# Another split of the last row sums in a graph layer, and one addition for the last tile's parts

**Profile.** The page is one execution under the profiler, slowest core; times in us unless marked ns, Lnnn a source line. Parts: engine busy times, 40 slices in busy tenths (PEclk is TensorE's granted clock), DMA queues, the critical chain, the costliest instruction groups (busy, mean ns, idle before and its releaser), DMA issues.

```text
span 159.5 us, 1266 instructions; the slowest of 8 cores (154.0 to 159.5 us)
## 1 busy us (share of the span) xinstructions
PE 109.4 (69%) x290; PEld 47.6 (30%) x290; DVE 113.7 (71%) x359; ACT 88.0 (55%) x120; POOL 47.3 (30%) x43
## 2 busy tenths in 40 slices
PE   0003999999903075759999179599999960999440
PEld 0000121121103031315455035254554410477330
DVE  0899978980998384999996337438989617594863
ACT  8993000000867493969985357931968716836530
POOL 8992000770214222217744022022144700000000
PEclk9999999999996559999999858999999998699998
DMA  5999999999999999987999999999999999841003
GB/s 171 253 283 318 306 353 329 330 337 320 347 327 323 345 319 327 358 292 249 268 305 314 306 336 358 332 336 336 345 318 341 344 322 334 282 190 76 7 0 131
DMA packets 6137, 45.74 MB, mean 287 GB/s; under 512 B 2236, under 2 KB 2237, under 8 KB 3063
## 3 DMA queue, kind: packets, MB, share of 16 engines
q0 software_dynamic: 4256, 35.18, 65.7%
q1 hardware_dynamic: 1874, 10.49, 21.1%
HBM read 71.83 MB, written 0.52 MB: 454 GB/s over the span
## 4 chain that ended last, share of the span: by engine, by line
DMA 60%; DVE 13%; ACT 12%; issue 6%; PE 2%; POOL 2%; SPq 2%; POOLq 0%; DVEq 0%
DMA slots<-table,fetch 32%; DMA slots<-last,fetch 14%; DMA adjT<-columns 14%; ACT slots L264 8%; ACT g L285 2%; DVE slots L367 2%; SPq L206 1%; PE z_ps L608 1%; POOL slots L241 1%; DVE own_rows L590 1%; DVE stats L381 1%; DVE g L373 1%; DVE own_rows L593 1%; POOL slots L245 1%; DVE z_sb L526 1%
## 5 line engine op out<-in xcount | busy, mean ns | idle before, releaser
L264 ACT ACTIVATE slots<-slots 128x2176 f32<-128x2176 f32 (+3 forms) x30 | 56.6, 1886 | 47.4 <-DMA slots<-table,fetch 44.9
L608 PE MATMUL z_ps<-adjT,g 128*128 128x512 f32 x96 | 48.5, 650 | 21.2 <-ACT g L285 21.2
L241 POOL DMA_INDIRECT slots<-table,fetch x24 | 28.0, 1166 | 70.4 <-ACT slots L264 33.4
L599 PE MATMUL deg_ps<-adjT,ones 128*1 128x512 f32 x64 | 29.8, 629 | 14.4 <-DMA adjT<-columns 14.4
L367 DVE SCALAR_TENSOR_TENSOR slots<-slots 128x960 f32<-128x960 f32 (+3 forms) x30 | 32.5, 1082 | 1.7 <-DMA slots<-direct_rows,fetch 1.6
L608 PEld LDWEIGHTS z_ps<-adjT,g 128*128 128x128 f32 x96 | 19.1, 208 | 44.7 <-ACT g L285 25.9
L381 DVE BATCH_NORM_STATS2 stats<-slots 128x6 f32<-128x256 f32 x24 | 10.2, 423 | 18.6 <-DMA slots<-table,fetch 18.5
L358 DVE TENSOR_REDUCE most<-adjT 128x4 f32<-128x2048 f32 x7 | 16.0, 2280 | 1.4 <-DMA adjT<-columns 1.3
L599 PEld LDWEIGHTS deg_ps<-adjT,ones 128*1 128x1 f32 x64 | 5.5, 87 | 37.7 <-issue 37.7
L285 ACT ACTIVATE g<-g,c 128x256 f32<-128x256 f32 x24 | 10.8, 498 | 5.1 <-DVE c L409 5.1
L259 ACT ACTIVATE slots<-ones 128x4352 f32<-128x4352 f32 x3 | 11.2, 3813 | 0.0
(11 more groups left out here) (80 smaller groups left out, 104.2 us busy)
## 6 DMA issues: line engine op xcount, KB each, us to landing
adjT<-columns SPq DMA_DIRECT2D x7, 1024.0 KB, 19.0
adjT<-own_columns SPq DMA_DIRECT2D x1, 1024.0 KB, 8.9
xs<-x_own SPq DMA_DIRECT2D x1, 512.0 KB, 3.8
direct<-x_direct SPq DMA_DIRECT2D x1, 512.0 KB, 5.9
w_sb<-weights SPq DMA_DIRECT2D x1, 512.0 KB
out<-own_rows SPq DMA_DIRECT2D x2, 256.0 KB, 2.1
slots<-table,fetch POOLq DMA_INDIRECT x24, 19.3
slots<-direct_rows,fetch POOLq DMA_INDIRECT x3, 21.4
```

The lines of the kernel that those rows point to most:

```text
L241: nc.gpsimd.indirect_dma_start(out=slots[:, t % RING, :], out_offset=None, in_=table[:, :], in_offset=at, bounds_check=DIRECT[0] * P - 1, ...
L264: nc.scalar.activation(cols, cols, ACT.Copy, accum_out=sum_act[:, at:at + 1]).then_inc(act_summed, 1)
L599: ins = pe.matmul(colsum_ps, ones[:, 0:1], adjT[:, t, :], start=(first and t == t0), stop=(last and t == t1 - 1))
L608: ins = pe.matmul(z_ps[:, half, k, :], g[:, t % BUFS, k * P:(k + 1) * P], adjT[:, t, :], start=first, stop=last)
```

**Old kernel.**

| what | value |
|---|---|
| time, median of 3 runs | 160.62 us (159.19 to 160.76) |
| span of the profiled execution, slowest core | 159.5 us (core 2) |
| spans of the 8 cores | 154.0 to 159.5 us |
| TensorE (PE) busy | 109.4 us, 69% |
| VectorE (DVE) busy | 113.7 us, 71% |
| ScalarE (ACT) busy | 88.0 us, 55% |
| GpSimd (POOL) busy | 47.3 us, 30% |
| DMA moved | 45.74 MB, mean 287 GB/s |
| chain that ended last, by engine | DMA 60%, DVE 13%, ACT 12% |

**Computes.**

```python
h = relu(layernorm(x))
A = adj + eye(4096)
deg = A.sum(axis=1)
dinv = where(deg > 0, rsqrt(deg), 0)
A = A * dinv[:, None] * dinv[None, :]
hw = concatenate([h[:2048] @ weightr, h[2048:] @ weightd])
return x + leaky_relu(A @ hw + bias, 0.01)
```

**Patch.** In tiles 24 to 26 ScalarE sums 1536 columns of each row instead of 2176, and VectorE the other 2560. Of the last tile's parts ScalarE sums 1280, 768 and 384 columns instead of 1024, 640 and 256. The six partial sums of the last tile go into a buffer of seven columns, whose first column GpSimd sets to 1.0 (the self loop) at the start; one reduction replaces the three additions that followed the parts.

```diff
-DIRECT_ACT_COLS = 2176
-LAST_ACT = [1024, 640, 256]
+DIRECT_ACT_COLS = 1536
+LAST_ACT = [1280, 768, 384]
...
+        last_sums = sb("last_sums", [P, 1 + 2 * len(LAST_PARTS)])
...
             nc.gpsimd.memset(ones[:], 1.0)
+            nc.gpsimd.memset(last_sums[:, 0:1], 1.0)
...
             def sum_last(n):
                 act.wait_ge(got_last[n], 16)
                 a = LAST_PARTS[n][0]
-                sum_columns(LAST, a, a + LAST_ACT[n], LAST + n)
+                sum_columns(LAST, a, a + LAST_ACT[n], last_sums[:, 1 + n:2 + n])
...
             def sum_last(n):
                 dve.wait_ge(got_last[n], 16)
                 a, b = LAST_PARTS[n]
-                sum_columns(LAST, a + LAST_ACT[n], b, LAST + n)
-
-            def add_last_sums(n):
-                s = slice(LAST, LAST + 1)
-                dve.wait_ge(act_summed, LAST + n + 1)
+                parts = len(LAST_PARTS)
+                sum_columns(LAST, a + LAST_ACT[n], b, last_sums[:, 1 + parts + n:2 + parts + n])
+
+            def add_last_sums():
+                dve.wait_ge(act_summed, LAST + len(LAST_PARTS))
                 dve.wait_ge(dve_step, steps[0])
-                step(nc.vector.scalar_tensor_tensor(out=degree[:, s], in0=sum_dve[:, LAST + n:LAST + n + 1],
-                                                    scalar=degree[:, s], in1=sum_act[:, LAST + n:LAST + n + 1],
-                                                    op0=ALU.add, op1=ALU.add))
+                step(nc.vector.tensor_reduce(degree[:, LAST:LAST + 1], last_sums[:], AX_X, ALU.add))
...
             sum_last(0)
             scale_direct(2)
-            add_direct_sums(LAST)
             sum_last(1)
-            add_last_sums(1)
             sum_last(2)
-            add_last_sums(2)
+            add_last_sums()
             invert_direct(LAST)
             scale_direct(3)
```

More of the change, by code:

```diff
@@ L111, in build_program @@
         spread = sb("spread", [P, OTHERS])
-        sum_act = sb("sum_act", [P, OTHERS + 2])
-        sum_dve = sb("sum_dve", [P, OTHERS + 2])
+        sum_act = sb("sum_act", [P, LAST])
+        sum_dve = sb("sum_dve", [P, LAST])
+        last_sums = sb("last_sums", [P, 1 + 2 * len(LAST_PARTS)])
         degree = sb("degree", [P, OTHERS])
@@ L260, in _, with sum_columns @@
                                      scale=0.0).then_inc(slot_cleared[s], 1)
-            def sum_columns(t, a, b, at):
+            def sum_columns(t, a, b, total):
                 cols = columns(t, a, b)
-                nc.scalar.activation(cols, cols, ACT.Copy, accum_out=sum_act[:, at:at + 1]).then_inc(act_summed, 1)
+                nc.scalar.activation(cols, cols, ACT.Copy, accum_out=total).then_inc(act_summed, 1)
             def sum_tile(t):
                 act.wait_ge(got[t % RING], arrived(t))
-                sum_columns(t, 0, ACT_COLS if t < DIRECT[0] else DIRECT_ACT_COLS, t)
+                sum_columns(t, 0, ACT_COLS if t < DIRECT[0] else DIRECT_ACT_COLS, sum_act[:, t:t + 1])
             def sum_last(n):
@@ L367, in sum_columns @@
                 return mark(nc.vector.scalar_tensor_tensor(out=left, in0=left, scalar=0.0, in1=right, op0=ALU.add,
-                                                           op1=ALU.add, accum_out=sum_dve[:, at:at + 1]))
+                                                           op1=ALU.add, accum_out=total))
             def rectify(t):
@@ L381, in take_tile @@
                 read = mark(nc.vector.bn_stats(stats[:, t, :], x_rows(t)))
-                sum_columns(t, ACT_COLS, N, t)
+                sum_columns(t, ACT_COLS, N, sum_dve[:, t:t + 1])
                 dve.wait_ge(dve_step, read)
@@ L433, in sum_direct @@
                 dve.wait_ge(got[t % RING], arrived(t))
-                sum_columns(t, DIRECT_ACT_COLS, N, t)
+                sum_columns(t, DIRECT_ACT_COLS, N, sum_dve[:, t:t + 1])
             def add_direct_sums(t):
```

**Estimate beforehand.** The prediction took the end to hang on the last gather's landing at 148.23 us and the sums up to the product at 150.98. The product moves to near 150.1; of 0.9 us, 0.8 off 160.6 gives 159.8 us, range 158.7 to 160.9.

**After the run.** Faster: a run takes 0.54% less time than it did.

The changed kernel takes 159.44 us (median of 22 runs), the kernel before 160.55 us in as many runs beside it. The ratio is 0.9946 with a 95% interval of 0.9923 to 0.9968: 0.54% faster, or 0.87 us (0.5 to 1.2 us). On another chip, where both kernels took about 157 us, the same change gave 0.9975 (0.9940 to 1.0011), about 0.4 us with zero just inside the interval.

A forecast was written before the change was run, and what follows sets the result against it.

The forecast's parts named there:

- The forecast of a change within 1%: Whole kernel: chance 0.75 of a time within 1% of before, 0.19 of faster by over 1%, 0.06 of slower.
- nothing behind the stretch changes: Behind the last tile's product: nothing changes; only a tiny write on GpSimd is added at the start.
- What VectorE loses: Last tile's sums: VectorE loses two additions, about 0.2 and 0.45 us with waits, and about 0.15 us of column sums.
- ScalarE's price per column: ScalarE's column sums: 0.83 ns a column, so tiles 24 to 26 fall by 0.53 us to 1.49 us.
- the earlier start: Tile 26: its degree comes some 0.3 us earlier, so VectorE no longer is last and the one addition follows ScalarE.
- The sum of terms: Landing to last product: product near 150.1 instead of 150.98, 0.9 us in all, of which 0.8 was taken.
- The landing that counts: Last tile's gathers: the end hangs on the part landing at 148.23 us, 23.05 us after its issue.
- The way to the other side: Gathers: they land about 1 us later as transfers of other cores collide, ending near 161.2 us; slower by over 1%: 0.06.

**Why the prediction was right, and which of its steps was not.**

**The main cause.** The kernel is faster because one addition of seven numbers replaced the chain of additions that VectorE ran between its last column sums. With that addition alone the stretch from ScalarE's start on the last tile to its product shrank from 4.09 to 3.37 us, and the mean span of the cores by 0.45 ± 0.13 and 0.48 ± 0.13 us on two chips; with the new column splits alone the stretch grew to 4.17 us and the mean span did not fall (+0.08 ± 0.10 us).

**The time.** Forecast were 0.8 us off and 159.8 us; measured were 0.87 us off by the ratio (0.5 to 1.2) and 159.44 us. The forecast of a change within 1% held as well. That the two numbers lie 0.1 us apart is in part luck: the rows account for 0.64 us, as the failed step below shows.

**That nothing behind the stretch changes, and that what it loses passes into the time: held in the main.** Nothing behind it changed (from the product to the start of the last addition of `x` it is 5.20 or 5.21 us on all eight cores after, and the same on the five cores before that had TensorE's full clock), the gathers moved the same bytes, ten added operations that put 1.88 us into the stretch made the kernel 2.4 us slower (1.5 to 3.2), and with the whole change the mean span fell by 0.64 ± 0.13 us, as much as its stretch. With the addition alone less arrived, 0.45 and 0.48 us (each ± 0.13) of 0.72, and where the rest went is open.

**What VectorE loses: held.** The prediction took away about 0.2 us for the addition ahead of its sums, 0.45 for the one between them and 0.15 of column sums, 0.8 together. Measured from tile 26's scale to the last product: 2.19 us before, 1.34 after, so 0.85; with the old splits it was 1.47, so the additions are worth 0.72 and the shorter columns 0.13. Of the 0.72, 0.18 us is the addition ahead of the sums, 0.47 the one between them, and 0.07 the last one, which the prediction had left out. The one between them was dear for its wait, not for its work: it was 0.22 us busy on one column, but put the next column sum 0.88 us behind the previous one, where 0.41 is enough. One reduction over seven columns took 0.16 us, as much as an operation on one column. These two equal durations fit what the Trainium skill states in "VectorE: DVE Perf Modes", in its section on the TRN2 errata, that operations with a source in SBUF are slower than their specification by a fixed cost per instruction.

**ScalarE's price per column: held.** Estimated were 0.83 ns a column and 1.49 us for 1536 columns; the trace has 1.48. The Trainium skill's "ScalarE: Activation LUTs" also has about 0.83 ns an element, in "Rules for kernel authors". The longer parts cost 0.10 us each (0.84 against 0.74 us, 0.51 against 0.42).

**The step that failed: the earlier start.** The prediction said that tile 26's degree comes some 0.3 us earlier, and that with this start VectorE is no longer last, so that the addition follows ScalarE. With the split of tiles 24 to 26 alone the degree did come earlier, 0.53 us on five of the eight cores (1.61 us after the tile's start instead of 2.14) and 0.43 on core 2. But the end did not hang on it. In ScalarE's program tile 26's root stands behind the last tile's first part, which ScalarE can't take up before it lands. In the kernel before, ScalarE already waited 0.34 to 0.38 us for that landing on four cores; with less work on tile 26 it waited 0.62 us on core 2. It took the part up 2.19 us after tile 26's start and began the root 3.25 us after that start, both as before. From the first part to the product the distance stayed 4.09 us, and the time did not move (ratio 1.0013, 0.9976 to 1.0049).

The prediction also left out what a larger first part does. In the changed kernel ScalarE works on it for 1.27 us instead of 1.06, with tile 26's root waiting behind it, so tile 26's scale, and VectorE's sums behind that, come 0.21 us later after the landing. VectorE stayed last: on core 2 ScalarE's last sum was read out by 151.80 us, VectorE's at 152.13, and the addition began at 152.24. On cores 3, 4, 6 and 7, where ScalarE took up the second part 1.55 to 1.60 us after the first and not 1.36 as on core 2, the two engines ended within 0.05 us of each other, VectorE last there too. The sum of terms was 0.9 us; the rows have 0.85 - 0.21 = 0.64 on cores that wait for the first part's landing. The 0.8 that was taken came near because it was already cut from 0.9, and because the measured interval holds 0.64 as well.

**The landing that counts: misread.** The prediction hung the end on the landing at 148.23 us, which is the second part's (ScalarE takes that part up at 148.26). It is the one named in the chain that ended last, but VectorE, which ran the end of the stretch, took its own sum of that part up only at 149.30, behind tile 26's scale. On the eight cores before, ScalarE took up the second part between 1.14 and 1.58 us after the first, and the product came 4.08 to 4.12 us after the first on all of them. So it is the start on the first part that set the end, and the second landing cost nothing.

**The way to the other side: not seen.** Gathers about 1 us later would have made 161.2 us. From the start on tile 26 to the start on the last tile's first part it is 2.19 us on core 2 before and after, and on the chip where mean spans were compared the change made the span shorter, not longer.

**What stays open.** How often TensorE's clock falls at the end, and whether the new splits add to the addition (0.19 ± 0.13 us between the mean spans of the whole change and of the addition alone). The clock does not carry the gain: the granted clock in the mean of all cores and compared runs was 0.9300 ± 0.0007 before and 0.9305 ± 0.0007 with the change, where a kernel with ten more operations in the stretch fell by 0.0105 and lost 1.15 us beyond them. But single cores do lose by it. In the one profile of before, cores 4, 6 and 7 ran part of their last matmuls at the lower clock, which cost them 0.94, 0.94 and 0.20 us; in two profiles of the change none of 16 cores did. On core 6 before, by windows (window in us; its length, TensorE's busy time and instructions, granted clock, DMA share, GB/s):

```profile
140.00:143.96 3.96, 3.96 (x19) 1.00 0.45 189
143.96:146.75 2.79, 0.00 (x1) 0.88 0.13 53
146.75:150.30 3.55, 3.55 (x9) 0.50 0.00 0
150.30:153.49 3.19, 3.19 (x9) 0.59 0.00 0
```

TensorE was idle for 2.79 us ahead of tile 26's matmuls, and the granted clock fell to 0.50 for them. Other cores in the profiles of before and after had an idle time of 2.0 to 2.9 us at that place and matmuls at the full clock, so a shorter wait makes the loss rarer at best; how often it comes in either kernel can't be read from so few profiles.

**What to carry to other kernels.**

At the end of a kernel that waits for its last transfers, look at the distance from one dependent tiny operation to the next behind the landing, not at their busy time: here an operation of 0.22 us held the next one up by 0.47 us, and partial results that are put side by side and added once come cheaper than a running sum. Before giving one engine less to do, look at what ends its next wait: where it is a landing, the freed time only becomes idle time. And before giving an engine a longer piece, look at which short operation stands behind it in its order: here the root of tile 26 stood behind the last tile's first part, so an earlier degree bought nothing.

**What the runs showed of the hardware that was not expected.**

Ten added operations of one column on VectorE made the product 1.88 us later but the cores 3.03 ± 0.23 us longer in the mean. In the profiled execution TensorE's clock fell in the last matmuls of six of eight cores, which accounts for 0.71 us in the mean of the eight; the rest of the 1.15 us is not explained. After 3.35 us of idle time on core 2 the granted clock was 0.53, and four matmuls of 128x256 took 1.95 us instead of 1.10. After an idle time of 1.86 us on core 1 of the same execution they took 1.10, though its first group of four for tile 26, ahead of that idle time, had taken 2.04 us. The Trainium skill's "TensorE: Matmul & The Clock Gate" has, in its part on the clock gate, a table of two states, 1.2 GHz and 2.4 GHz; the stretches here agree, with 0.50 and 1.00 of full speed as the levels (0.53 is a stretch that has some of both).
